# Second and third attention: the turned maxima copied once and spread over four heads by a small DMA

## The edit

The 12 turned rows are copied once, as 12x512, into MT, a tile that the first attention already has. A DMA on the SyncE queue (`join`) then writes them under the four heads. TensorE waits for the DMA's semaphore where it waited for the copy. In both small attentions split and turn move one tile sooner (the split from step 5 to step 4 of ten, the turn from 7 to 6). The joins are put into SyncE's program between the other DMAs. The wait for the expert weights moves from the start of the second attention to where they are used.

```diff
+SMALL_SPLIT_STEP = GROUP_TILES - 6
...
+            def join(s, name, g):
+
+                s.work.wait_copied(sp, 0, name)
+                rows = MT[SHIFT_ROW:SHIFTED, g % 2, :].rearrange("p (o t) -> p o t", o=1)
+                sp.dma_start(QS[SHIFT_ROW:SHIFTED, GROUP * g:GROUP * g + GROUP, :],
+                             rows.to_broadcast([SHIFTED - SHIFT_ROW, GROUP, T])).then_inc(s.joined.sem, 16)
+
             def spill_and_stack(s, b):
 
                 for g in range(GROUPS):
                     sp.wait_ge(s.stack[g].sem, s.stack[g].at(b, 0))
+                join(s, "turn1", 1)
                 spill(s, b)
                 for g in range(GROUPS):
+                    if g == 1:
+                        join(s, "turn2", 2)
+                    if g == 2:
+                        join(s, "turn3", 3)
+                    if g == 3:
+                        join(s, "next_turn", 0)
 
                     sp.wait_ge(s.scores.sem, s.scores.at(b, GROUP_TILES * (g + 1)))
                     stack_queries(s, g)
...
+            join(B0, "turn0", 0)
             sp.wait_ge(A2.pv.sem, A2.pv.at(0, ST_TILES))
...
-            for k in range(B - 1):
-                keep_rows(M0, k, k)
+            keep_rows(M0, 0, 0)
+            keep_rows(M0, 1, 1)
+            join(B2, "turn1", 1)
+            keep_rows(M0, 2, 2)
+            join(B2, "turn2", 2)
+            join(B2, "turn3", 3)
...
+            join(C0, "turn0", 0)
             for s in C1:
                 spill_and_stack(s, 0)
...
+            for g in range(1, GROUPS):
+                join(C2, f"turn{g}", g)
...
-                    s.work.wait_copied(pe, b, f"turn{g}")
+                    if s.joined is None:
+                        s.work.wait_copied(pe, b, f"turn{g}")
+                    else:
+                        pe.wait_ge(s.joined.sem, s.joined.at(b, 16 * g))
...
-                        if n % GROUP_TILES == GROUP_TILES - 3:
+                        if n % GROUP_TILES == SMALL_SPLIT_STEP + 2:
                             if g < GROUPS:
                                 turn_max(s, 0, f"turn{g}", g)
...
-                    s.work.wait_copied(pe, 0, "next_turn")
+                    pe.wait_ge(s.joined.sem, s.joined.at(0, 16 * GROUPS))
...
-            pe.wait_ge(loaded_moe, 16 * 6)
             small_attention((B0, B1, B2), second_products, ROTATED, BWv, BWo, lambda: None, first_routing)
...
-                    rows = src[SHIFT_ROW:SHIFTED, 0:T].rearrange("p (o t) -> p o t", o=1)
-                    last = v.tensor_copy(QS[SHIFT_ROW:SHIFTED, GROUP * g:GROUP * g + GROUP, :],
-                                         rows.to_broadcast([SHIFTED - SHIFT_ROW, GROUP, T]))
+                    last = v.tensor_copy(MT[SHIFT_ROW:SHIFTED, g % 2, :], src[SHIFT_ROW:SHIFTED, 0:T])
```

More of the change, by code:

```diff
@@ L244, in small_names @@
         g = n // GROUP_TILES + 1
-        if n < ST_TILES and n % GROUP_TILES == GROUP_TILES - 3:
+        if n < ST_TILES and n % GROUP_TILES == SMALL_SPLIT_STEP + 2:
             if g < GROUPS:
@@ L528, in __init__ @@
                     "y", "pieces", "high", "latents")]
+                self.joined = tallies.get("joined")
                 self.split, self.spilt, self.done = [tallies.get(k) for k in ("split", "spilt", "done")]
@@ L565, in small_phases @@
             stacks = {f"stack{g}": (16 * STACK_READS, 0) for g in range(GROUPS)}
-            stage = Stage.first(tag, work, norms=norms, step=(steps + 3, 0), pieces=(1, 0), split=(2, 0), spilt=(spills, 0),
+            stage = Stage.first(tag, work, norms=norms, step=(steps + 3, 0), pieces=(1, 0), joined=(16, 0), split=(2, 0), spilt=(spills, 0),
                                 **{k: (0, starts.get(k, 0)) for k in core}, **stacks)
@@ L573, in small_phases @@
                 if b < B - 1:
-                    more = dict(step=steps + 3 * GROUPS + last_steps * (b > 0), pieces=GROUPS)
+                    more = dict(step=steps + 3 * GROUPS + last_steps * (b > 0), pieces=GROUPS, joined=16 * GROUPS)
                     work = small_names(own, small_following(products), ["v"])
                 else:
-                    more = dict(step=3 * (GROUPS - 1) + 2 * last_steps, pieces=GROUPS - 1, var=0, rstd=0, normed=0, split=0,
+                    more = dict(step=3 * (GROUPS - 1) + 2 * last_steps, pieces=GROUPS - 1, joined=16 * (GROUPS - 1), var=0, rstd=0, normed=0, split=0,
                                 spilt=0, **{f"stack{g}": 0 for g in range(GROUPS)})
@@ L989, in first_maxima @@
                 turn_max(s, 0, "turn0", 1)
-                s.work.wait_copied(pe, 0, "turn0")
+                if s.joined is None:
+                    s.work.wait_copied(pe, 0, "turn0")
+                else:
+                    pe.wait_ge(s.joined.sem, s.joined.at(0, 16))
             def attention(s, b, passes, of_maxima, high, low, per_bank, own, following, next_maxima):
@@ L1323, in first_routing @@
                 if n == LOGITS_STEP:
+                    pe.wait_ge(loaded_moe, 16 * 6)
                     logits(M0, range(B - 1))
@@ L1561, in first_routing @@
                 e = n - WEIGHT_STEP
+                if e == 0:
+                    act.wait_ge(loaded_moe, 16 * 6)
                 if 0 <= e < EXPERTS:
@@ L1574, in _ @@
             attention(A2, 0, HD_A ** -0.5, 1, before_second)
-            act.wait_ge(loaded_moe, 16 * 6)
             act.wait_ge(zeroed, 2)
@@ L1746, in attention @@
                 divisions = division_steps(per_bank)
+                split = SMALL_SPLIT_STEP if s.high is None else GROUP_TILES - 5
                 for n in range(STEPS + 1):
@@ L1754, in attention @@
                         g = n // GROUP_TILES + 1
-                        if g < GROUPS and n % GROUP_TILES == GROUP_TILES - 5:
+                        if g < GROUPS and n % GROUP_TILES == split:
                             split_maxima(s, b, step, g, "max")
-                        if g < GROUPS and n % GROUP_TILES == GROUP_TILES - 3:
+                        if g < GROUPS and n % GROUP_TILES == split + 2:
                             turned(s, b, f"turn{g}", g)
-                        if following is not None and n == ST_TILES - 5:
+                        if following is not None and n == ST_TILES - GROUP_TILES + split:
                             split_maxima(s, b, step, 0, "next_max")
-                        if following is not None and n == ST_TILES - 3:
+                        if following is not None and n == ST_TILES - GROUP_TILES + split + 2:
                             turned(s, b, "next_turn", 0)
```

## The computation

```python
# second attention (its q and k are rotated first)
scores = jnp.einsum('bqhd,bkhd->bhqk', q, k) / math.sqrt(hd)
scores = jnp.where(causal, scores, -1e9)
probs = jax.nn.softmax(scores, axis=-1)
attn = jnp.einsum('bhqk,bkhd->bqhd', probs, v).reshape(Bb, Tt, d) @ Wproj
...
# third attention
scores = jnp.einsum('bhqd,bhkd->bhqk', q, k) / jnp.sqrt(jnp.float32(HEAD_DIM))
scores = jnp.where(causal, scores, -jnp.inf)
attn = jax.nn.softmax(scores, axis=-1)
ctx = jnp.einsum('bhqk,bhkd->bhqd', attn, v)
```

## Baseline

| what | value |
|---|---|
| median of 3 runs | 1206.19 us (1205.05 to 1207.98) |
| the profiled execution, time and span | 1203.65 us, span 1201.9 us |
| VectorE and TensorE matmul busy over the span | 892.8 us (74%), 971.8 us (81%) |
| 640 to 680 us, second attention: VectorE, TensorE busy | 36.93 of 40 us, 35.89 of 40 us |
| 1040 to 1080 us, third attention: VectorE, TensorE busy | 35.08 of 40 us, 36.30 of 40 us |
| who waited for the copies into QS | weight loads of the scores 19.2 us in 16 waits, their matmuls 15.7 us in 14 |
| `k_pieces<-piece`, a DMA of 128 KB | 2.4 us median from issue to landing |

### Its profile

One profiled execution on the slowest core, in us unless ns is written; L12 is line 12 of the kernel. 1 busy time (PEld: TensorE's weight loads), 2 busy tenths in 40 slices (PEclk: granted clock), 3 DMA queues, 4 the chain that ended last, 5 costly groups with the idle time before them and its releaser, 6 DMA issues.

```text
span 1201.9 us, 20143 instructions
## 1 busy us (share of the span) xinstructions
PE 971.8 (81%) x6268; PEld 642.4 (53%) x6300; DVE 892.8 (74%) x2282; ACT 585.6 (49%) x1036; POOL 529.9 (44%) x904
## 2 busy tenths in 40 slices
PE   5799989998999898867878788545942488898887
PEld 3377767776777676643434445224941245354434
DVE  3879978997799779968898988841214588898933
ACT  3367746774777465703545354513610145454642
POOL 2078728872887288902232332117226123232320
PEclk9799999999999999968898987666975589999999
DMA  5000000000000000560303130004314221313100
GB/s 143 1 1 2 1 1 1 0 0 1 0 0 0 18 1 14 116 164 14 100 15 102 28 105 28 0 10 49 66 44 115 52 74 41 89 40 88 35 9 26
DMA packets 60662, 47.97 MB, mean 40 GB/s; under 512 B 14332, under 2 KB 56992, under 8 KB 60576
## 3 DMA queue, kind: packets, MB, share of 16 engines
q1 hardware_dynamic: 57888, 42.40, 13.2%
q0 software_dynamic: 2688, 4.54, 2.5%
HBM read 33.70 MB, written 12.58 MB: 39 GB/s over the span
## 4 chain that ended last, share of the span: by engine, by line
PE 49%; DVE 33%; issue 10%; POOL 3%; ACT 2%; DMA 1%; another core or an unknown queue 0%; DVEq 0%; ACTq 0%; POOLq 0%
PE scores L927 8%; DVE MX L1680 8%; PE work L889 7%; PE values L949 7%; PE work L898 6%; PE values L963 4%; PE scores L923 3%; PE work L1074 3%; DVE sums L1727 3%; PE values L1273 2%; POOL G L836 2%; DVE QS L1704 2%; PE scores L928 2%; DVE MX L1676 2%; DVE yT L1723 2%
## 5 line engine op out<-in xcount | busy, mean ns | idle before, releaser
L1421 ACT ACTIVATE PS<-scores 128x512 f32<-128x512 f32 x320 | 187.1, 598 | 188.2 <-PE scores L923 185.5
L801 POOL TENSOR_SCALAR_AFFINE_SELECT PS<-PS 128x256 f32<-128x256 f32 (+1 forms) x320 | 121.5, 383 | 329.2 <-ACT PS L1421 327.1
L793 POOL TENSOR_TENSOR PL<-full,PH 128x512 fp32r<-128x512 f32 x160 | 205.7, 1286 | 29.9 <-POOL full L781 29.5
L1680 DVE TENSOR_REDUCE MX<-work 128x1 f32<-128x512 f32 (+2 forms) x384 | 177.0, 504 | 35.9 <-PE work L900 34.9
L898 PE MATMUL work<-KS,QS 72*128 72x512 bf16 (+3 forms) x512 | 151.8, 338 | 57.7 <-DVE MX L1680 24.5
L1396 ACT ACTIVATE full<-scores 128x512 f32<-128x512 f32 x160 | 95.5, 597 | 123.6 <-PE scores L928 67.3
L923 PE MATMUL scores<-QS,KS 108*128 108x384 bf16 (+3 forms) x512 | 134.7, 328 | 20.8 <-DVE QS L1704 15.7
L1672 DVE CUSTOM_DVE_ANT_0 work<-work,causal 128x128 f32<-128x128 f32 (+3 forms) x256 | 119.3, 502 | 28.2 <-PE work L898 26.3
L781 POOL TENSOR_SCALAR_AFFINE_SELECT PH<-PH 128x256 fp32r<-128x256 f32 (+1 forms) x160 | 60.7, 380 | 141.8 <-ACT PH L1397 141.1
L1727 DVE RECIPROCAL sums<-sums 128x128 f32<-128x128 f32 x128 | 120.5, 941 | 0.0
L898 PEld LDWEIGHTS work<-KS,QS 72*128 72x128 bf16 x512 | 54.1, 106 | 100.6 <-DVE MX L1680 30.9
(11 more groups left out here) (208 smaller groups left out, 2045.2 us busy)
## 6 DMA issues: line engine op xcount, KB each, us to landing
QS<-q_pieces SPq DMA_DIRECT2D x96, 96.0 KB
KS<-k_pieces SPq DMA_DIRECT2D x96, 96.0 KB
k_pieces<-piece SPq DMA_DIRECT2D x40, 128.0 KB, 2.4
q_pieces<-piece SPq DMA_DIRECT2D x24, 128.0 KB, 2.4
W<-in_w SPq DMA_DIRECT2D x1, 2048.0 KB, 8.4
exp_out<-sums SPq DMA_DIRECT2D x8, 256.0 KB, 2.3
rows_home<-yT SPq DMA_DIRECT2D x4, 256.0 KB, 2.3
out<-X SPq DMA_DIRECT2D x4, 256.0 KB, 2.3
```

Source lines behind the costliest of these rows:

```text
L793: nc.gpsimd.tensor_tensor(PL[:, n % P_RING, :], full[:, n % FULL_RING, :], PH[:, n % P_RING, :].bitcast(F32), ALU.subtract).then_inc(s.low ...
L801: nc.gpsimd.affine_select(blocks, blocks, [[0, blocks.shape[1]], [1, P]], ALU.is_ge, nought, base=0, channel_multiplier=-1).then_inc(s.cau ...
L1421: nc.scalar.activation(PS[:, n % PS_RING, :], st[n % ST_BANKS][:, :], ACT.Exp, scale=HD_S ** -0.5).then_inc(s.probs.sem, 1)
L1680: last = v.tensor_reduce(MX[:, g % 2, i, h % GROUP:h % GROUP + 1], src[:, c:c + w], AX_X, ALU.max, negate=True)
```

## On the chip

The edit cost 4.8% of the run time.

The changed kernel takes 1264.02 us (median of 4 runs, 1259.69 to 1271.22) where the kernel before took 1207.09 us beside it: a ratio of 1.0476, 95% interval 1.0423 to 1.0530, so 57 us slower. The profiled execution has a span of 1263.0 us against 1201.9.

A forecast was written before the change was run, and what follows sets the result against it. VectorE and TensorE were taken to pace each other in the small attentions; 28.5 us for late turn2 joins plus 2 for expert weights minus 10 gained gave about 20 us slower, set at 1222 us, range 1204 to 1238 us.

The forecast's parts named there:

- What bounds the stretch: In the small attentions VectorE and TensorE pace each other; VectorE is busy 36.93 of 40 us between 640 and 680.
- The copies: On VectorE, 32 copies of 1.23 us become about 0.41 us each, saving 0.82 us each, 26 us in all.
- turn2 behind the stack reads: Six joins, second and third attention, land 7 and 5 us late, losing 5.5 and 4 us each, 28.5 together.
- The 26 joins that find the queue free: In the small attentions TensorE's gate hardly moves; each such join gains 0.4 us (an estimate), about 10 us in all.
- The tile of lead: In the small attentions it and the smaller copy give back about 1.9 us before a DMA landing of some 2.4.
- The expert weights: Now loaded behind the first join, they may hold up the next join by about 2 us.
- The sum: Whole kernel: 28.5 + 2 - 10, about 20 us slower, set a little lower at 1222 us; chance of slower 0.82.

## Review

### Why the prediction was right in its direction and wrong in its size

The main cause of the 57 us is that a DMA's landing, 2.60 us, was put between VectorE's copy and the first score tile of each group. That tile is a gate: TensorE waits there for the turned maxima, and the wait lies on the chain that paces both small attentions. The DMA costs in two ways, both shown by runs: in six turns it is also issued late (some 32 us), and in the other 26 the landing is longer than what is gained ahead of it (1.2 us for each in the same order of work).

**What bounds the stretch.** It was said that VectorE and TensorE pace each other. The chain of waits does run through both. Saved VectorE time was worth nothing here: its busy time fell by 21 us while its idle time ahead of the maxima rose from 35.9 to 101.6 us.

**The copies.** It was said that a single copy takes 0.41 us; it takes 0.43. Right.

**turn2 behind the stack reads.** It was said that in six sequences the join of turn2 (the one for tile 20) is issued behind the spill's landing and six stack reads, lands some 5.2 us after the first read, and loses 28.5 us in all. In the sequence followed here TensorE's first score behind it started 5.7 us after the first read (649.56 to 655.30 us), after a wait of 6.9 us. With these six turns copied directly again the kernel took 1229.27 instead of 1264.02 us, by the ratios 32 us less. With only the issue moved ahead of the wait for the spill it took 1237.47 us, 26 us less. This step was right in mechanism and nearly in size.

**The 26 joins that find the queue free: the step that failed.** It was said that the smaller copy and the tile of lead give back about 1.9 us ahead of a landing of some 2.4 us, that TensorE's gate so hardly moves, and that each such join gains 0.4 us, 10 us in all. The times were nearly right; the gain drawn from them was not there. In a group with a free queue the way from TensorE's gate to the next split became 0.38 us shorter and the way from the split to the end of the copy 1.47 us (2.71 instead of 4.18), 1.85 us together. Against that stand 2.60 us of landing, so the group grew by 0.77 us, from 10.18 to 10.95. By the forecast's own figures, 2.4 against 1.9 us, the gate already opened 0.5 us later in every group. The gain of 0.4 us was put in without a working; it needed VectorE's freed time to shorten the loop by itself, while the chain runs once around through the DMA and through 4.1 us of TensorE's work that the change leaves as long as it was. Measured for the kernel: with the six others out of the way the ratio was still 1.0207, some 25 us slower and not 10 us faster. With the split and turn put back to their old steps as well, the 26 joins cost 41 us, 1.6 us each.

The Trainium skill, in "DMA: Bandwidth & Descriptors", section "Rules for kernel authors", says that below 64 KB a transfer pays mostly overhead and that a DMA should be issued early and waited for late. The trace agrees: the join carries 48 KB and takes 2.60 us, where a spill of 128 KB takes 2.4 us at the median, and issuing six of the joins sooner gave back 26 us.

**The tile of lead** (split and turn one tile sooner) was counted as a gain only. Alone it made the kernel 1231.95 us, a ratio of 1.0215, mostly because the copy of 1.23 us then stands ahead of the weighing that frees a bank for TensorE: with the weighing put ahead again the ratio was 1.0066, with TensorE's values put ahead of the turn as well 1.0002. The order alone doesn't explain the kernel with joins, though: the same two edits on the kernel with 26 joins and six direct copies left it no faster (1240.68 us against 1229.27), and TensorE's wait mostly moved from the turn (29.9 to 9.3 us) to the joins (from 6.9 to 18.4 us at the scores). Between copies and joins in that same order lie 31 us.

**The expert weights** were given 2 us, for holding up the next join. That was not found: the next join was issued 0.09 us after its copy ended, and no wait of TensorE for it shows. The first score tile of the second attention starts 2.7 us later (544.5 against 541.8 us), and the wait ahead of it is for the first join itself, 3.1 us against 1.3 us for the copy.

**The sum.** Forecast were 28.5 + 2 - 10, about 20 us slower; measured are about 32 + 25. The sign of the last term and its 35 us are nearly the whole miss. The traces tell where the time lies (from the starts of the exponentials of tiles 0, 10, 20 and so on). The profiled executions before and after are 61.1 us apart: 36.7 us in the six groups that wait for a late join, 16.4 us in the other groups of the two attentions, 2.7 us ahead of them, and 5.3 us between the two attentions, in the expert layer. In that last stretch TensorE's mean granted clock, a mix of its full and its half level, was 0.67 against 0.70; in the second attention it was 0.83 against 0.85, in the third 0.90 against 0.94. What the lower clock is worth by itself no run shows. With the six turns copied directly the profiled execution was still 22.5 us longer than before, and 6.4 of these lie in the six groups without a join at their end, so not all of the 25 us is the landing.

### What to carry to other kernels

A DMA that replaces part of a copy on a waited-for path must be charged with its whole time from issue to landing, here 2.60 us for 48 KB against 0.8 us saved; follow one period of the chain of waits and add up each leg before and after. Where one engine issues all DMAs in program order, the place of a small DMA can cost more than the DMA: behind a wait for other transfers it was issued 6.1 us after its data were ready. Where a step is moved sooner on one engine, look at what the engine did there before: with split and turn one tile sooner and nothing else the kernel was 2.15% slower, and 0.66% with the small operation that frees a buffer put ahead of the long copy again.

### What the runs showed of the hardware that was not expected

The 12x512 copy takes 0.43 us and the 128x512 copy of the first attention 0.41: a tenth of the partitions is no cheaper. The 48 KB join within on-chip memory landed no sooner (2.60 us) than the 128 KB spills to DRAM (2.4 us median). One join holds the issuing engine for 0.82 us (median), where one stack read of 96 KB holds it about 0.38 us.

A wait's name is not its cause: with 26 joins TensorE waited 29.9 us for the split and 6.9 us for the DMA. With the order around the turn changed the first fell to 9.3 us, the second grew to 18.4, and the kernel was no faster, as two waits on one loop would do.
